# The mixture stages: the first routed tile's registers, rows and projections put ahead of the last early group's result on TensorE

## What was changed

On TensorE, at the end of the early groups, the registers of the first four tiles and the transposition of tile 0's rows come ahead of the group's last down product, and the result's transposition comes behind tile 0's projections A. The wait for the sixth addition to X goes. ScalarE makes tile 0's columns ahead of the copy of the result, and copies the late columns behind tile 1's silus. VectorE waits for the last down product itself, clears the unused part of `hT`, hands out the next tile's row numbers, and adds the sixth result to X inside tile 0.

```diff
 # VectorE
-shared(chunk, end, EARLY_GROUPS, lagging(beside))
+shared(chunk, lambda g: None, EARLY_GROUPS, lagging(beside))
+dve.wait_ge(s_dS, len(EARLY_GROUPS) * NC)
 own(dve.memset(hT[:, :, Z], 0.0))
 dve.wait_ge(s_xin[0], 16)
 dve.tensor_copy(take[:, 0:1], source[:, 2:3]).then_inc(s_take, 1)
...
                 dve.tensor_copy(take[:, 1 - s:2 - s], source[:, ds(t + 3, 1)]).then_inc(s_take, 1)
+            if isinstance(t, int) and t == 0:
+                end(EARLY_GROUPS[-1])
             dve.wait_ge(s_gB, t + 1)
 # ScalarE
-shared(chunk, copy_out, EARLY_GROUPS, lagging(beside))
-act.wait_ge(s_route, 1)
-act.activation(late_cols[:], cols[:, LATE_GROUPS[0] * SEG:GROUPS * SEG], ACT.Copy).then_inc(s_late, 1)
+def end_early(g):
+    next_columns(0, 0)
+    copy_out(g)
+def keep_late():
+    act.wait_ge(s_route, 1)
+    act.activation(late_cols[:], cols[:, LATE_GROUPS[0] * SEG:GROUPS * SEG], ACT.Copy).then_inc(s_late, 1)
+shared(chunk, end_early, EARLY_GROUPS, lagging(beside))
...
         act.activation(gated[HIGH, Z], GATE_Z, ACT.Silu).then_inc(s_gZ, 1)
+        if isinstance(t, int) and t == 1:
+            keep_late()
-next_columns(0, 0)
 run(act.Fori, body)
 # TensorE
+def end_early(g):
+    pe.wait_ge(s_route, 1)
+    if n:
+        pe.wait_ge(lodgers_in, 16 * LODGERS)
+    find(0)
+    turn_in(0, 0)
+    down(g, NC - 1)
 def body(t, s, i):
     if exists(t):
         pe.wait_ge(s_xT2, t + 1)
         pe.wait_ge(s_weights, t + 1)
         wait(pe, s_hA, t)
         up(t, s, range(CA)).then_inc(s_upA, 1)
+        if isinstance(t, int) and t == 0:
+            turn_out(EARLY_GROUPS[-1])
         if exists(t + 1):
             turn_in(t + 1, 1 - s)
...
-pe.wait_ge(s_route, 1)
-if n:
-    pe.wait_ge(lodgers_in, 16 * LODGERS)
-turn_in(0, 0)
-pe.wait_ge(s_xS, GROUPS - LATE)
-run(pe.Fori, body, find)
+pe.wait_ge(s_cols, 1)
+shared(chunk, end_early, EARLY_GROUPS, lagging(beside))
+run(pe.Fori, body, lambda m: None if isinstance(m, int) and m == 0 else find(m))
```

More of the change, by code:

```diff
@@ L1264, in end @@
                                 turn_out(g)
-                            pe.wait_ge(s_cols, 1)
-                            shared(chunk, end, EARLY_GROUPS, lagging(beside))
                             def columns(where, rows, at, width):
```

## What the kernel has to compute

```python
def ffn(x):                                    # x: layer-normed tokens, 4096 x 128
    out = swiglu(x, shared_gate_up, shared_down)          # shared expert, all tokens
    probs = softmax(x @ gate_weight.T)                    # 8 experts
    top_p, sel = top_k(probs, 2)
    top_p = top_p / (sum(top_p) + 1e-8)
    cw = sum(top_p[..., None] * one_hot(sel, 8), axis=2)
    for e in range(8):
        out = out + cw[..., e:e+1] * swiglu(x, experts_gate_up[e], experts_down[e])
    return out
# swiglu(x, gate_up, down): h = x @ gate_up.T; g, u = split(h); (silu(g) * u) @ down.T; inner width 938
```

## Baseline

| | before |
|---|---|
| median of 3 runs | 2241.92 us (2238.49 to 2246.43) |
| the profiled execution's own time | 2237.22 us |
| its span in the profile | 2235.4 us |
| PE busy (TensorE, matmul) | 2071.2 us, 93% |
| DVE busy (VectorE) | 1499.4 us, 67% |
| ACT busy (ScalarE) | 1195.1 us, 53% |
| POOL busy (GpSimd) | 1445.1 us, 65% |
| mean granted TensorE clock | 0.957 of full speed |

### Its profile

How to read it: one execution, slowest core, us unless ns; L and a number is a source line. 1 busy time by engine, 2 the same in 40 slices (tenths; PEclk the granted TensorE clock), 3 DMA queues, 4 the chain that set the end, 5 groups by cost and what they waited for, 6 DMA issues and landing times. The chain is left out here.

```text
span 2235.4 us, 42564 instructions
## 1 busy us (share of the span) xinstructions
PE 2071.2 (93%) x14462; PEld 1576.5 (71%) x14463; DVE 1499.4 (67%) x2769; ACT 1195.1 (53%) x2375; POOL 1445.1 (65%) x957
## 2 busy tenths in 40 slices
PE   6998999999999988999999888989789999999998
PEld 5776546999999635666666656666554479999994
DVE  6777583333333559999999999999976633333335
ACT  4665322222222249999899898988832222222222
POOL 7675003767767319999999999998940047676660
PEclk9999999999999989998889999999899999999999
DMA  7000100000000422322332222222233000000004
GB/s 293 1 0 2 38 1 10 26 25 25 25 23 25 110 67 92 99 95 88 97 100 92 95 96 96 96 93 90 86 143 129 3 17 25 23 26 24 24 24 117
DMA packets 72200, 141.93 MB, mean 63 GB/s; under 512 B 9964, under 2 KB 43758, under 8 KB 69783
## 3 DMA queue, kind: packets, MB, share of 16 engines
q1 hardware_dynamic: 62998, 121.87, 16.4%
q0 software_dynamic: 9088, 18.63, 3.0%
HBM read 123.82 MB, written 16.65 MB: 63 GB/s over the span
## 5 line engine op out<-in xcount | busy, mean ns | idle before, releaser
L2124 POOL TENSOR_TENSOR m_seen<-m_state,experts 128x1024 f32<-128x1024 f32 x256 | 599.5, 2362 | 64.3 <-DVE m_state L2178 59.9
L2178 DVE TENSOR_TENSOR_SCAN m_state<-experts,ps 128x512 f32<-128x512 f32 x448 | 541.1, 1236 | 5.4 <-PE ps L1682 4.5
L1699 PE MATMUL ps<-ident,m_seen 128*128 128x128 f32 x2048 | 302.1, 296 | 27.4 <-POOL m_seen L2124 27.4
L1699 PEld LDWEIGHTS ps<-ident,m_seen 128*128 128x128 f32 x2048 | 264.6, 154 | 72.5 <-POOL m_seen L2124 44.8
L1903 ACT ACTIVATE experts<-delta,experts 128x512 f32<-128x512 f32 x448 | 291.3, 713 | 1.0 <-DVE delta L2204 0.5
L1411 POOL COPY f_weights<-experts 128x1898 f32 x142 | 252.2, 1776 | 23.5 <-issue 23.0
L1386 POOL DMA_INDIRECT expert_out<-f_yout,f_back_to x142 | 140.3, 988 | 181.6 <-issue 156.2
L1276 PE MATMUL ps<-zu,f_weights 128*128 128x128 f32 x1988 | 244.3, 277 | 5.3 <-issue 3.7
L1276 PE MATMUL first_up_ps<-f_xT,f_weights 128*128 128x128 f32 x1988 | 244.4, 277 | 5.0 <-issue 3.5
L1276 PEld LDWEIGHTS ps<-zu,f_weights 128*128 128x128 f32 x1988 | 234.7, 193 | 8.4 <-issue 8.3
L1276 PEld LDWEIGHTS first_up_ps<-f_xT,f_weights 128*128 128x128 f32 x1988 | 234.8, 193 | 8.2 <-issue 8.1
(11 more groups left out here) (393 smaller groups left out, 3937.9 us busy)
## 6 DMA issues: line engine op xcount, KB each, us to landing
experts<-m_rows SPq DMA_DIRECT2D x144, 512.0 KB, 3.7
experts<-in_experts SPq DMA_DIRECT2D x17, 1461.0 KB, 19.3
tokens<-f_rows SPq DMA_DIRECT2D x8, 512.0 KB, 5.1
f_rows<-expert_out SPq DMA_DIRECT2D x8, 512.0 KB, 7.1
f_cols<-expert_out SPq DMA_DIRECT2D x8, 512.0 KB, 7.3
expert_out<-f_yout,f_back_to POOLq DMA_INDIRECT x142, 2.3
out<-X SPq DMA_DIRECT2D x4, 512.0 KB, 3.2
X<-in_x SPq DMA_DIRECT2D x4, 448.0 KB, 6.3
```

The lines of the kernel that those rows point to most:

```text
L1699: mm = pe.matmul(Y[:, i // 2, at:at + P], seen[:, n % SEEN, h, i * P:(i + 1) * P], ident[:], is_transpose=True, start=(n == 0 and at == 0) ...
L2124: pool.tensor_tensor(seen[:, n % SEEN], state[:, n % RING], c_rep[:, Q % C_RING, n % C_GROUP, :].unsqueeze(1).to_broadcast([P, HALF, SEG]) ...
L2178: dve.tensor_tensor_scan(state[:, n % RING, h, :], decay_, drive_, before_, ALU.mult, ALU.add).then_inc(s_state, 1)
```

## On the chip

Run time stayed within half a per cent, down by 0.43%.

| | before | after |
|---|---|---|
| median of 15 runs | 2240.27 us (2237.85 to 2249.59) | 2232.42 us (2228.61 to 2237.9) |
| ratio after / before | | 0.9957, 95% interval 0.9948 to 0.9967 |
| the profiled execution's own time | 2237.22 us | 2230.36 us |
| its span | 2235.4 us | 2228.6 us |
| mean granted TensorE clock | 0.957 | 0.963 |

The kernel became faster by 0.43%, which is 9.6 us of 2240.27 (interval 7.4 to 11.6 us). This ratio is estimated from all runs; the two medians alone differ by 7.9 us, which lies within the interval. The forecast was 6.5 us.

A forecast was written before the change was run, and what follows sets the result against it. TensorE was taken to bound both mixture stages; 2.7 and about 2.5 us of gap plus 1.6 us of clock in the second, less some 0.3 us of small waits, gave 6.5 us off 2241.92: 2235.5 us, range 2231 to 2241.

The forecast's parts named there:

- the copy, the addition and the loads: Early-to-routed hand-over: taking them out of the gap saves 2.7 us in the second stage, about 2.5 in the first.
- the clock in the first mixture: Tile 0's projections A, first mixture: clock, already falling ahead of 366 us, probably falls again and they stay slow.
- only in the gap: Second mixture: clock 1.00 up to 1804 us, fell only in the gap; full clock expected, another 1.6 us less.
- the gap the prediction left: Between last down product and tile 0's projections: about 1.2 us of the 4.3 and 3.9 us remains.
- the delay by the loads: Register loads beside the wait for chunk 7's product should delay the last down product by about 0.5 us.
- small waits: Allowance of some 0.3 us set against the gain from full clock in the second mixture.
- tile 1's weights: Slower case: tile 1 waits for weights, loads unhidden, half clock longer; about 1 us lost per stage, 2244 us.
- ScalarE's copy of the late columns: Moved into a tile where ScalarE is idle over half the time, so it costs nothing.
- within 0.3%: Whole kernel: time changes by no more than 0.3%, chance 0.53; faster by over 0.3% had 0.42, slower 0.05.

## Looking back

### Why the kernel became faster by more than was forecast

**The cause.** At the hand-over from the early groups to the first routed tile, TensorE stood still in the kernel before between the last early group's last down product and tile 0's projections: it waited for ScalarE's copy of the result, for VectorE's addition to X, and through four register loads. The change puts the loads and tile 0's row transposition beside the wait for chunk 7's product, and the result's transpositions behind the projections. The time from the start of the last down product to the projections fell from 5.39 us in the first mixture and 5.03 us in the second to 1.05 us, the down product's own time. Without the idle time the clock stayed at 1.00 where it had been at 0.5, and projections A took 1.89 us instead of 3.49 us from their start to the next instruction's. Over both mixtures this is +8.3 us for the gap and +3.2 us for the clock, less 0.5 us for a later down product, 0.9 us for the moved transpositions and 0.5 us ahead of tile 1: 9.6 us by one trace of each kernel. The runs gave 9.6 us (7.4 to 11.6), their medians 7.9 us.

**Where time is lost at the hand-over.** The prediction took TensorE as what bounds these stages, and took the copy, the addition and the loads out of the gap. That held. No single one of them makes the gain. The measure is the distance on TensorE from the last early group's last gate/up matmul (chunk 7) to tile 1's projections A, in the first and the second mixture. With the loads alone moved in the kernel before, it went only from 12.98 and 12.61 us to 12.17 and 12.04. In the changed kernel (8.05 and 7.91 us), putting the loads alone back gave 9.90 and 9.82 us, and putting the transpositions alone back ahead of the projections gave 10.26 and 10.03 us. Each of the two is needed for a gap without idle time, and the gap without idle time is what goes with the full clock. In no run was the wait for the addition to X the only thing taken away. These are distances in one trace of each kernel; the whole times are too coarse to confirm them. With the loads alone put back the kernel took 2232.62 us in four runs, no slower than the change (2232.42), and that is not explained.

**The step that failed: the clock in the first mixture.** The prediction argued that the clock had begun to fall there before the long gap (mean 0.91 from 364 to 366 us), so that it would fall again and the projections would stay slow. It stayed at 1.00 in both mixtures, worth 1.6 us more. Two things were wrong with the step. First, the early fall is no property of the first mixture. It came behind two short waits, about 0.55 us ahead of the last down product and 0.69 us behind it, and these stand in both mixtures. In the kernel before, the result's transpositions behind them took 0.98 us in the first mixture and 0.66 us, full clock, in the second. With the loads alone moved ahead, and with the gap alone filled by two extra matmuls, it was the other way round: 0.66 us in the first, and 1.09 and 1.02 us in the second. What decides between the two is not known. Second, the change takes the wait behind the down product away. The only idle time left on the array ahead of tile 0's projections is 0.60 us (0.47 us in the second mixture) ahead of the transposition of the rows, and then work is unbroken.

That idle time tips the clock is shown best by one pair of kernels. With the loads put back, TensorE idled 0.44 and 0.76 us around the down product (0.44 and 0.68 us in the second mixture) and the projections took 3.65 us in both mixtures. With one extra matmul in the second of these idle times and nothing else changed they took 1.95 us in both, and the distance fell from 9.90 to 8.34 us and from 9.82 to 8.33 us. The whole times of the two, 2232.62 and 2234.2 us, do not show it. The Trainium skill ("TensorE: Matmul & The Clock Gate", What's actually happening) says that "activity releases the throttle", and that the throttle goes by how busy TensorE has been of late; the pair agrees, since only activity was added. The traces of all eight kernels agree too: the clock fell in each of the ten hand-overs with idle time between the last down product and the projections, and in none of the six without it.

In the second mixture the prediction expected full clock, and that came. Its reading that the clock had fallen "only in the gap" there was not quite the trace's: the granted clock was still 1.00 from 1804 to 1806 us and 0.51 over the projections that follow.

**Terms of the wrong size.** Of the gap the prediction left 1.2 us: 0.5 us for the delay by the loads and 0.66 us for the transpositions, more in the first mixture at half clock. The delay was 0.31 and 0.19 us. The loads have no row of their own; by the rows around them they fall between the release of chunk 6's down product (363.74 us) and the row transposition (365.51 us), 0.1 us after VectorE ended chunk 7's product (365.40 us). The transpositions took 0.43 us from start to start, since what follows them overlaps their end; the 0.66 us in the row is the duration of four with the last one's end. Together with the small waits that come next, the part outside the clock was 6.4 us where 4.9 were forecast (2.5 and 2.7, less 0.3 for small waits). The other 1.6 us of the miss are the clock's: 3.2 us where 1.6 were forecast.

**A small wait that came.** The prediction allowed 0.3 us for small waits and named tile 1's weights only as a way to a slower kernel. TensorE idled 0.29 us ahead of tile 1's projections at 371.08 us, and GpSimd's copy of tile 1's weights, the likely cause, ended at 370.98 us. It stands behind a row gather that waits for VectorE to hand out the row numbers. By the trace this stretch cost 0.27 and 0.25 us, 0.5 us in all; no run took it away.

**ScalarE's copy of the late columns.** The prediction gave it no cost in tile 1. That is so: from tile 1's projections A to tile 2's it is 5.32 us with the copy behind tile 1's silus and 5.31 us in the kernel before. But the copy had also cost nothing in its old place: put back there it left the distance at 8.01 and 7.94 us.

**The range.** The time after, 2232.42 us, lies in the forecast range of 2231 to 2241 us. The chances leaned to "within 0.3%", and it came to 0.43%; the clock in the first mixture and the smaller remains of the gap make the difference.

### What to carry to other kernels

At a hand-over between two TensorE stages, look for work of the next stage that needs nothing of the last one's result, and put the result's way out (copy, transposition, addition) behind it; register loads go beside a wait that is there anyway. Price such a change twice: once by the idle time that it removes, and once by the clock of the work that follows, since here idle times of 0.44 and 0.76 us around one short product went with a next 16 matmuls that took almost twice as long. For that reason moves that each leave some of the idle time can give less alone than together: by the distances the loads alone gave 1.4 us, everything but the loads 5.9 us, and all of it 9.6 us. And a stretch of a few microseconds is better judged by distances in the trace than by the whole time, which spread over 12 us in 15 runs of the kernel before and over 9 us in 15 of the kernel after. One trace of each kernel leaves open how often the clock falls, so several hand-overs should be looked at.

### What the runs showed of the hardware

- The clock can fall behind short idle times. Two waits of 0.44 and 0.76 us around a 1.1 us matmul went with it in the first mixture of one kernel, and 0.44 and 0.68 us in the second; in another kernel 0.57 and 0.88 us, and 0.51 and 0.88 us. In the kernels that idled only ahead of the row transposition (0.47 to 0.60 us) it stayed at 1.00, in all four hand-overs seen.
- It does not fall at the same point each time. Behind waits of about 0.55 and 0.69 us the transpositions ran slow in one mixture and at full clock in the other, in three kernels, and not always in the same mixture. In the second mixture of the kernel before it was 1.00 through 2.46 us of idle time and fell as the projections began.
- A slow spell costs by what is put into it. In the kernel before, idle time took much of it, and projections A lost 1.6 us in each mixture. With the clock falling earlier, the transpositions and part of projections B were slow too. With two extra matmuls in it these took 2.98 us from their start to the next instruction instead of about 1.9 us (twice the 0.97 us of one such matmul at full clock), and in the second mixture the projections behind them ran at full clock.
- The four register loads have no record of their own. With the loads put back, projections A start 1.88 us after the last down product's start, and 1.12 us of that is the product itself. The kernel before shows 1.87 us with nothing to wait for where the loads stand, so they ran in part beside the product: TensorE's instruction stream ran ahead of the array. The Trainium skill ("Perfetto Trace Analysis", Tensor Engine Instruction) describes it so: once a matmul is pushed into the queue, the sequencer is ready for the next instruction. This trace agrees, as only 0.76 us of the 1.88 show as idle.
